# A Mamba layer with a ternary feed-forward layer on eight cores: the first chunk's x transposed by TensorE, the first dt weights cast into their ring, other casts reordered, ternary weights over two stages

## What was changed

Chunk 0's normalised x is transposed by TensorE against the identity, in eight groups of four 128x128 blocks, and ScalarE copies each group into xqF; its stores and its transposing load are gone. The first two tiles of the dt weights are cast straight into the ring that the matmuls read, and stored to DRAM from there. The casts of the next dt weights and of the first z weights follow directly and no longer wait for the first turned w. The 128 ternary slots are spread by 19/8 steps instead of 15/8, so that the last 22 fall into stage 1; their ring has three buffers instead of six, and loads are issued four slots ahead instead of six. The buffers no longer overlap ybr, so its load drops two waits.

```diff
 def first_parts():
-    out = [(-50 + 2 * c, (("x", 0, c), 0)) for c in range(EC)]
+    out = [(BEGIN + 4 + 2 * tg + h, (("tr", tg, h), 0)) for tg in range(4) for h in range(2)]
+    out += [(-50 + 2 * c, (("x", 0, c), 0)) for c in range(EC)]
     out += [(-18 + s, q) for s, q in enumerate(dt_parts(0, 0))]
...
 PARTS += last_parts()
-for _m, _t in ((0, 72), (1, 136), (2, SL + 8 * N + 5)):
+for _m, _t in ((0, 88), (1, 164), (2, SL + 8 * N + 5)):
     PARTS.append((_t, (("ms", _m), 0)))
...
         put("dve", _t2 + (1 if _tg < 4 else 3), "ln1", _tg)
-        put("sp", _t2 + (2 if _tg < 4 else 4), "xnstore", _tg)
-put("sp", BEGIN + 12, "xnturn", 0)
+        if _tg >= 4:
+            put("sp", _t2 + 4, "xnstore", _tg)
 put("sp", 36, "xnturn", 1)
...
                                       for j in range(32)]):
-    PREP.append((_pass, _m, _j, _i * 15 // 8 + 6))
+    PREP.append((_pass, _m, _j, _i * 19 // 8 + 6))
 for _i, (_pass, _m, _j) in enumerate([(a, 2, j) for a in ("abs", "tern")
                                       for j in range(32)]):
     PREP.append((_pass, _m, _j, SL + 5 * N + 2 + (_i * 96) // 64 + (10 if _i >= 32 else 0)))
 NP0 = 128
-RP = 6
+RP = 3
 for _i, (_pass, _m, _j, _t) in enumerate(PREP):
-    put("sp", _t - (6 if _i < NP0 else 2), "pload", _i)
+    put("sp", _t - (4 if _i < NP0 else 2), "pload", _i)
     if _pass == "abs":
...
 CASTS = ([(BEGIN + i, "x", i) for i in range(8)]
-         + [(BEGIN + 8, "dt", 0), (-8, "z", 0), (-1, "dt", 1)]
+         + [(BEGIN + 8, "first", 0), (BEGIN + 9, "first", 1),
+            (BEGIN + 10, "dt", 1), (BEGIN + 11, "z", 0)]
          + sorted([(32 * j - 62, "dt", j) for j in range(2, 8)]
...
         _t = max(NEED[_w] - _lead, BEGIN + 20)
+        if _w[0:2] == ("wdt", 0) and _w[2] < 2:
+            assert _i == _w[2]
+            put("sp", -3 + _i, "firststore", _i)
+            continue
         if _w[1] == 0 and _w[0] in ("wdt", "wz"):
...
     (ybr,) = region([("ybr", [128, EC * CH], BF16, False)])
-    pf0, p8a = region([("pf0", [128, RP * 1024], F32, False),
-                       ("p8a", [128, 4 * 1024], FP8, False)])
+    _, pf0, p8a = region([("low", [128, EC * CH], BF16, False),
+                          ("pf0", [128, RP * 1024], F32, False),
+                          ("p8a", [128, 4 * 1024], FP8, False)])
     (wx0,) = region([("wx0", [128, EC * 1024], BF16, False)])
...
                 n = NBUSE["n", tg]
-                sp.wait_ge(s_nbst[n % 2], 16 * (n // 2 + 1))
+                sp.wait_ge(s_nbst[n % 2], nb_value(n))
             if ch > 1:
                 sp.wait_ge(s_part, part_value(("z", ch - 1, EC - 1)))
-            dst = xqF if ch == 0 else xnF
-            sp.dma_start(out=dst[:, :], in_=xn_s[ch].rearrange("d t j -> (d t) j"),
+            sp.dma_start(out=xnF[:, :], in_=xn_s[ch].rearrange("d t j -> (d t) j"),
                          transpose=True).then_inc(s_xnF, 16)
...
                     sp.wait_ge(s_part, DONE[RING["F"][i - RF]][1])
+                    if i - RF < 2:
+                        sp.wait_ge(s_wdst, 32)
                 dst = blk(wF, i % RF, 2048)
...
 
+        def first_store(i):
+            sp.wait_ge(s_first[i], 16)
+            sp.dma_start(out=wdt_s[i * 128:i * 128 + 128, :], in_=blk(wF, i, 2048)
+                         ).then_inc(s_wdst, 16)
+
         def w_store(key):
...
                     sp.wait_ge(s_part, part_value(("d", p - 1, 0, 1)))
-                else:
-                    for s in s_pst0:
-                        sp.wait_ge(s, 16 * 16)
-                    sp.wait_ge(s_psgn, 64)
             for s in s_ybst:
...
                     gp.wait_ge(s, 16)
-            elif (kind, j) in (("z", 0), ("dt", 1)):
-                gp.wait_ge(s_wt[0 if kind == "z" else 1], 16)
-            if i >= 3:
+            elif (kind, j) == ("dt", 2):
+                gp.wait_ge(s_wt[1], 16)
+            if i >= 3 and CASTS[i - 3][1] == "first":
+                gp.wait_ge(s_first[CASTS[i - 3][2]], 16)
+            elif i >= 3:
                 gp.wait_ge(s_cast[i - 3], 16)
...
                              ).then_inc(s_cast[i], 16)
+                return
+            if kind == "first":
+                gp.dma_start(out=blk(wF, j, 2048), in_=w_dt[j * 128:j * 128 + 128, :]
+                             ).then_inc(s_first[j], 16)
                 return
...
                 sc.copy(blk(xs, ch % 2 * EC + c), src[:, :]).then_inc(s_actev, 1)
+            elif key[0] == "tr":
+                _, tg, h = key
+                dst = xqF[:, h * 2048:h * 2048 + 2048].rearrange("j (d t) -> j d t", d=4)
+                sc.copy(dst[:, :, tg * 128:tg * 128 + 128],
+                        src[:, :].rearrange("j (d t) -> j d t", d=4)).then_inc(s_actev, 1)
             elif key[0] == "bc":
...
         def nb_free(n):
-            if n >= 2:
-                ve.wait_ge(s_nbst[n % 2], 16 * (n // 2))
+            if 2 <= n < 6:
+                ve.wait_ge(s_part, part_value(("tr", n - 2, 1)))
+            elif n >= 6:
+                ve.wait_ge(s_nbst[n % 2], nb_value(n - 2))
 
...
             if ring == "F":
-                te.wait_ge(s_wf[i % RF], 16 * (i // RF + 1))
+                if i < 2:
+                    te.wait_ge(s_first[i], 16)
+                else:
+                    te.wait_ge(s_wf[i % RF], 16 * (i // RF + (i % RF > 1)))
                 return blk(wF, i % RF, 2048)
...
                 if kind == "x" and c == 0:
-                    te.wait_ge(s_xnF, 16 * (ch + 1))
+                    if ch == 0:
+                        te.wait_ge(s_actev, ACT_ORD["tr", 3, 1])
+                    else:
+                        te.wait_ge(s_xnF, 16 * ch)
                 src = xqF if ch == 0 else xnF
                 for k in range(DC):
                     m = te.matmul(b0[:, :], blk(wt, k, 128), blk(src, k),
                                   start=(k == 0), stop=(k == DC - 1))
+            elif kind == "tr":
+                _, tg, h = key
+                te.wait_ge(s_ln1, tg + 1)
+                for d in range(4):
+                    at = tg % 2 * D + (4 * h + d) * 128
+                    m = te.matmul(b0[:, d * 128:d * 128 + 128], nb[:, at:at + 128],
+                                  ident[:, :], start=True, stop=True)
             elif kind == "bc":
                 ch = key[1]
                 if s == 0:
```

More of the change, by code:

```diff
@@ L163 @@
     if _s == FINAL[_key]:
-        if _key[0] in "zgx" or _key[0] == "bc":
+        if _key[0] in ("z", "g", "x", "bc", "tr"):
             EVICT[_key] = ("act", _t + 1)
@@ L326, with nb_value @@
                if w[0] == "ln2c"])
+def nb_value(n):
+    return 16 * (n // 2 - 1)
 NB_TERN = sum(t < PREP[NP0][3] for t, _, _ in NB)
@@ L329 @@
 NBUSE = {(k, i): n for n, (_, k, i) in enumerate(NB)}
-NB_TERN = sum(t < PREP[NP0 + 32][3] for t, _, _ in NB)
-assert all(t < PREP[NP0 + 32][3] or t > PREP[-1][3] + 2 for t, _, _ in NB)
 LN = {w[1:]: n for n, w in enumerate(
@@ L552, in build_program @@
         sem(n) for n in ("pabs", "prnd", "psgn", "asum", "mcol"))
-    s_wxst, s_x0 = sem("wxst"), sems("x0l", 2)
+    s_wxst, s_x0, s_wdst, s_first = (
+        sem("wxst"), sems("x0l", 2), sem("wdst"), sems("first", 2))
     s_all = sem("all_out")
@@ L813, in p_load @@
                     for b, s in enumerate(s_nbst):
-                        sp.wait_ge(s, 16 * ((NB_TERN + 1 - b) // 2))
+                        sp.wait_ge(s, nb_value(NB_TERN - 1 - (NB_TERN + 1 + b) % 2))
                 s, before = s_pl1[n % 3], i - 3 if n >= 3 else -1
@@ L840, in sync_program @@
                     wx_store(w[1])
+                elif w[0] == "firststore":
+                    first_store(w[1])
                 elif w[0] == "xnstore":
```

## What the kernel has to compute

```python
xz = layernorm(x) @ W_in.T                  # x [2048, 1024] a core, W_in [4096, 1024]
x_ssm, z = split(xz)                        # 2048 channels each
B, C = x_ssm @ W_B.T, x_ssm @ W_C.T         # 16 states
dt = softplus(x_ssm @ W_dt.T + b_dt)        # W_dt [2048, 2048]
h = exp(dt * A) * h + dt * B * x_ssm        # a scan over 2048 steps, [2048, 16] states
y = (sum_n(h * C) + D * x_ssm) * silu(z)
x = x + (y @ W_out.T) * sigmoid(gate)
# feed-forward: weights to -1, 0, 1 times their mean absolute value, activations to 8 bits
g, u = (bitlinear(layernorm(x), w) for w in (w_gate, w_up))   # [4096, 1024]
x = x + bitlinear(silu(g) * u, w_down)
```

## Where the time went without the edit

| what | value |
|---|---|
| time, median of 3 | 2662.97 us (2659.57 to 2665.46) |
| profiled execution: its time, its span | 2655.28 us, 2653.7 us |
| busy share of PE, DVE, ACT, POOL over the span | 72%, 72%, 55%, 49% |
| x matmuls of chunk 0, in the chain of waits | 62.8 to 93.0 us, with no wait for a cast |
| DMA in slices of 5 us | idle (0 to 1 tenth) from 65 to 105 us |
| scans from 200 to 700 us | 222 |
| VectorE's waits for ternary tiles, 200 to 700 us | 38.1 + 24.0 us, 8 times each |

### One profiled run, no edit

How to read it: one execution, slowest core, us unless ns; L and a number is a source line. 1 busy time by engine, 2 the same in 40 slices (tenths; PEclk the granted TensorE clock), 3 DMA queues, 4 the chain that set the end, 5 groups by cost and what they waited for, 6 DMA issues and landing times.

```text
span 2653.7 us, 33520 instructions; the slowest of 8 cores (2630.6 to 2653.7 us)
## 1 busy us (share of the span) xinstructions
PE 1900.4 (72%) x8640; PEld 881.1 (33%) x8790; DVE 1898.1 (72%) x2111; ACT 1462.2 (55%) x2413; POOL 1312.9 (49%) x1117
## 2 busy tenths in 40 slices
PE   0625566655568787766977799859775998695997
PEld 0212232222233343323433344424332444242443
DVE  1327577876887877884888988957988889793541
ACT  0327687876753698765443676654344766340530
POOL 1026465654665645444665655646566655680000
PEclk9857788787798999877998999979887999798999
DMA  8388999999855575687565422384553223847576
GB/s 162 87 204 231 240 256 232 270 228 220 237 172 164 174 206 180 199 211 212 173 202 169 144 72 70 98 204 144 180 176 95 72 72 93 192 162 223 174 201 195
DMA packets 419689, 464.02 MB, mean 175 GB/s; under 512 B 283440, under 2 KB 328880, under 8 KB 418992
## 3 DMA queue, kind: packets, MB, share of 16 engines
q1 hardware_dynamic: 416448, 440.76, 58.0%
q0 software_dynamic: 3056, 21.10, 5.3%
HBM read 365.31 MB, written 100.79 MB: 176 GB/s over the span
## 4 chain that ended last, share of the span: by engine, by line
PE 36%; DMA 20%; DVE 16%; ACT 9%; issue 8%; SPq 7%; DVEq 4%; POOL 1%; ACTq 0%; POOLq 0%
PE ps L1380 11%; DVE H_t L1273 9%; PE ps L1401 7%; PE ps L1341 4%; PE ps L1390 4%; DMA w_s<-wv 4%; PE u_ps L1427 4%; DMA xt<-x 3%; PE y_ps L1412 3%; PE ps L1354 3%; SPq L780 3%; ACT a_t L953 3%; DMA xn_s<-nb 2%; DMA q_s<-gu 2%; DVE diag L1239 1%
## 5 line engine op out<-in xcount | busy, mean ns | idle before, releaser
L920 POOL TENSOR_TENSOR hc<-H_t,Cb 128x512 bf16<-128x512 f32 x1024 | 1223.3, 1199 | 909.7 <-DVE H_t L1273 901.7
L1273 DVE TENSOR_TENSOR_SCAN H_t<-a_t,h_state,u_ps 128x512 f32<-128x512 f32 x1024 | 1250.7, 1262 | 139.4 <-PE u_ps L1427 99.9
L953 ACT ACTIVATE a_t<-dtb,A_all 128x512 f32<-128x512 bf16 x1024 | 680.0, 712 | 184.8 <-DVE H_t L1273 184.1
L1427 PE MATMUL u_ps<-diag,wT 128*128 128x256 bf16 x2048 | 337.9, 292 | 384.2 <-DVE H_t L1273 372.7
L1380 PE MATMUL ps<-wF,xqF 128*128 128x512 fp8e4 x2048 | 486.1, 392 | 56.8 <-ACT gu L999 49.2
L1412 PE MATMUL y_ps<-hc,ident 128*128 128x512 bf16 x938 | 311.3, 409 | 131.4 <-POOL hc L920 73.2
L1427 PEld LDWEIGHTS u_ps<-diag,wT 128*128 128x128 bf16 x2048 | 197.6, 102 | 588.6 <-issue 499.7
L947 ACT COPY h_state<-H_t 128x2 f32<-128x2 f32 x384 | 72.1, 188 | 453.1 <-DVE H_t L1273 451.8
L1380 PEld LDWEIGHTS ps<-wF,xqF 128*128 128x128 bf16 x2048 | 204.2, 101 | 295.1 <-issue 93.6
L1341 PE MATMUL ps<-xs,wF 128*128 128x512 bf16 x998 | 263.1, 416 | 5.0 <-ACT xs L983 1.1
L1354 PE MATMUL ps<-xnF,wI 128*128 128x512 bf16 x744 | 221.2, 449 | 61.3 <-DMA wI<-win_s 36.7
(11 more groups left out here) (89 smaller groups left out, 1282.8 us busy)
## 6 DMA issues: line engine op xcount, KB each, us to landing
wF<-wq_s SPq DMA_DIRECT2D x144, 512.0 KB, 3.8
wF<-wdt_s SPq DMA_DIRECT2D x64, 512.0 KB, 4.7
pf<-w_g SPq DMA_DIRECT2D x64, 512.0 KB, 7.7
pf<-w_u SPq DMA_DIRECT2D x64, 512.0 KB, 8.1
wF<-wout_s SPq DMA_DIRECT2D x64, 512.0 KB, 4.4
wI<-win_s SPq DMA_DIRECT2D x112, 256.0 KB, 5.2
xt<-w_d SPq DMA_DIRECT2D x43, 512.0 KB, 5.4
q_s<-gu SPq DMA_DIRECT2D x16, 1024.0 KB, 7.8
```

The lines of the kernel that those rows point to most:

```text
L920: gp.tensor_tensor(blk(hc, t % RC), blk(H_t, t % RH), blk(Cb, t % N), ALU.mult).then_inc(s_hc, 1)
L953: sc.activation(blk(a_t, tau % RA), blk(dtb, k % 3), ACTF.Exp, scale=A_all[:, tau % SL:tau % SL + 1]).then_inc(s_exp, 1)
L1273: ve.tensor_tensor_scan(blk(H_t, tau % RH), blk(a_t, tau % RA), u_tile(tau), h_state[:, at:at + 1], ALU.mult, ALU.add).then_inc(s_scan, 1)
L1427: m = te.matmul(u_ps[:, at:at + 256], blk(wT[k % 3], b, 128), diag[:, dg:dg + 256], start=True, stop=True)
```

## Measured

Faster: a run takes 1.3% less time than it did.

The changed kernel takes 2626.4 us (median of 4 runs, 2624.34 to 2648.87) against 2664.22 us before (4 runs): a ratio of 0.9874, with a 95% interval of 0.9831 to 0.9917. By the ratio that is about 34 us faster (the medians differ by 38). The forecast was 68 us. Executions recorded as slow, in which one die has a clearly lower granted clock, are left out of every time given here.

A forecast was written before the change was run, and what follows sets the result against it. It took a serial chain of transfers to bound the kernel before the first scan and the DMA engines to bound the first stage; -40 - 18 - 35 + 25 = -68 us gave 2595 us, between 2560 and 2632.

The forecast's parts named there:

- The start: Before the first scan: PE transposes replace x's DRAM trip, x matmuls wait only for weight casts, end near 50 us: -40 us.
- The moved casts: SyncE's queue before the scans: first z and second dt weight casts come earlier, worth up to 28 us, counted as -18.
- Stage 0: First stage, DMA 94% busy: 22 of 128 ternary tiles leave, 57 us of transfers; 35 us kept as gain.
- the shorter ring: First stage: with three buffers loads leave about 9 us ahead, land after 7.7 us in the median; some arrive late.
- Stage 1: Second stage, VectorE 86% busy in a stretch: 22 moved roundings of 0.865 us and some waits cost +25 us.
- The way to slower: Shorter lead: 128 tiles each 1 us later, second stage another 30 us, about 2690 us; slower given 0.06.

## Review

### Why the prediction was half right

**The main cause.** The kernel is 34 us faster because its first 16 scan steps are done 55 us earlier (138.6 us against 193.3 us). It is no more than that because the other half of the change, the ternary weights over two stages, did not pay: it cost 22 us at the head of stage 1 and gave 7 in stage 0, where its ring was cut from six buffers to three, and the lead of its loads from six slots to four, at the same time. This was measured on kernels whose transposing loads were made plain loads, which left every stretch up to step 312 within 3 us. With six buffers and a lead of six kept in stage 0 such a kernel took 2602.01 us where the one with three took 2632.67 us on the same chip. With the start alone changed and all ternary work as before the change it took 2623.97 us, which the intervals do not tell apart from the whole change.

**The start, put at 40 us for the x path: right in size, in part for another reason.** The prediction had the x matmuls wait for the casts of their weights and end near 50 us instead of 93. They ended at 54, but waited for no cast: the last had landed by 45 us. They began at 23.8 us, behind layer norm and 2 us of transposes and copies (about 10 us were put for these), and took the same 30 us as before. That pace came out near the forecast time of the casts is luck. With the moved casts put back and the rest of the change kept, step 16 came at 156.1 us, 40 us sooner than in the kernel before on the same chip (195.8 us; both with plain loads in place of transposing ones).

**The moved casts, put at 18 of up to 28 us: right in size, but a balance of two effects.** They take 22 us off the first 16 steps (80.0 to 58.3 us) and put the first step 8 us later (76.1 to 83.9 us), because the load of the z weights moved up with their cast: on SyncE's queue, which issues in order, it stands ahead of the first store of w and waits for the cast until 69.2 us (w is ready at 62.2 us, stored at 69.7). In the same interval the queue takes 6.12 us to issue the store of B and C, so either of the two would have held w to about 69 us. 14 us are left at step 16. At the last scan only 2 us of them are seen, but these two kernels ran on different chips and stretches with the same work scatter by 9 us, so what is left of them at the end stays open.

**Stage 0, put at 35 us: the step that failed.** The sum took 57 us of transfers off the stage and allowed 22 us for the shorter ring. Both terms were mis-sized. The saving from the moved tiles was 38 us, not 57: in the kernels with plain loads and six buffers, steps 16 to 256 took 517.2 us with 106 tiles in the stage and 555.3 us with all 128. Bytes over the rate of a busy stretch give all of the time only where transfers set every step; here VectorE and ScalarE were each about 75% busy as well. The moved tiles also took their work on these two engines along, 22 x 0.868 = 19 us of roundings and 22 x 1.136 = 25 us of ScalarE, a term that the prediction put at nothing in stage 0; how much of the 38 us is owed to transfers and how much to this work, no run separates. And the shorter ring cost 29 us, not 22: with 106 tiles, 546.1 us with three buffers against 517.2 with six; with all 128 it cost 45 us (600.7 against 555.3). So 9 us were left, and the changed kernel showed 7.

The trace shows how the shorter ring cost it. The loads landed no later (median 7.1 us with three buffers, 7.6 with six), but they left later: with three buffers a load is issued only four slots ahead and not before ScalarE is done with the tile three before it. From issue to use passed 9.6 and 7.5 us in the two readings of the weights, against 13.2 and 10.2 before. SyncE's queue stood for a free buffer 39.7 us in the changed kernel and 3.3 us in the kernel before (first reading alone), and 109.5 + 144.1 us with three buffers and all tiles in stage 0. The engines that use the tiles stood 155 to 176 us with three buffers and 88 to 115 us with six (eight cores, both with the wider spacing and plain loads). In the one program order of VectorE and ScalarE a late tile also holds the scans and decays behind it. Whether the buffers or the lead cost more stays open, as every run changed both. The Trainium skill (Trainium Kernel Development and Optimization, Best Practices) says to double-buffer so that DMA overlaps with compute. The runs agree that more buffers with a longer lead give more overlap, and show that three with a lead of four slots were too few for this load (29 us).

**Stage 1, put at +25 us: right.** Its first 56 steps went from 117.1 to 139.5 us. On the slowest cores VectorE's busy time in them rose by 18 us (94.9 to 112.5), about the 19 us of the 22 roundings, and its idle time by 4 us (23.5 to 27.8): the roundings and some waits, as forecast.

**The sum.** -55 at step 16 (58 forecast), -7 in the rest of stage 0 (35 forecast), +22 at the head of stage 1 (25 forecast), and +6 behind it, within the scatter of stretches with the same work: -33 us.

**The way to slower** was the shorter lead. It was the right danger: at the old spacing it made the kernel 44 us slower than six buffers did (2668.01 against 2623.97 us). At the wider spacing it took the gain only. The sum given for that way does not come out: 128 tiles at 1 us and another 30 us on top of the forecast 2595 us are 2753 us, not 2690.

### What to carry to other kernels

When work is spread out to relieve the DMA engines, price the buffers that pay for it as a term of its own: read the landing time of the loads, tail included, against the time between issue and use, and look at whether the issuing queue stands for a free buffer. A lower DMA share with unchanged step times, as here 93% to 83%, can mean that transfers now leave too late, and not that they were never the limit; keeping the buffers and the lead told the two apart. And where a transfer is issued earlier by one queue, what waits for it on another, which works in order, may have moved up with it: look at what stands behind that wait.

### What was not expected of the hardware

With plain loads of the same bytes in place of transposing ones, the changed kernel moved 15% fewer packets (351,817 against 411,641, at 461.92 MB both), and no stretch of it changed by more than 3 us. The store of B and C ahead of stage 0 took SyncE's queue 3.7 to 7.6 us to issue on the eight cores of the changed kernel, while the cast of the z weights ran, and 0.33 us on all eight of the kernel before; no run shows why. The loads of ternary tiles, 512 KB each, landed between 3.9 and 29.4 us after issue in the changed kernel, with a median of 6.6 us; a lead of four steps of 2.3 us (448.9 us for 192 of them) covers the median and not the tail.
